# Transformer layer on 8 cores: identity loaded with the first token tile, two token tiles projected per value weight quarter, output sums placed between the maxima

**Trace summary.** The page is one execution under the profiler, slowest core; times in us unless marked ns, Lnnn a source line. Parts: engine busy times, 40 slices in busy tenths (PEclk is TensorE's granted clock), DMA queues, the critical chain, the costliest instruction groups (busy, mean ns, idle before and its releaser), DMA issues.

```text
span 356.8 us, 6095 instructions; the slowest of 8 cores (354.5 to 356.8 us)
## 1 busy us (share of the span) xinstructions
PE 332.8 (93%) x2116; PEld 295.5 (83%) x2116; DVE 246.7 (69%) x457; ACT 213.0 (60%) x369; POOL 133.2 (37%) x117
## 2 busy tenths in 40 slices
PE   2799999999999999999978999899999999999991
PEld 1488888888898888898867787799999999999980
DVE  4486144546566756868787859899988686778555
ACT  2432154566465657777978957568877566576322
POOL 0649369725365552759867412400000000000002
PEclk9989999999999999999999999999999999999996
DMA  6993488939467283898989251999999999830003
GB/s 203 321 316 112 104 194 227 200 122 190 124 140 188 78 178 99 208 254 210 187 258 306 116 178 57 300 323 328 350 344 335 342 355 328 290 130 2 0 3 122
DMA packets 25276, 72.43 MB, mean 203 GB/s; under 512 B 3429, under 2 KB 8693, under 8 KB 22550
## 3 DMA queue, kind: packets, MB, share of 16 engines
q1 hardware_dynamic: 25242, 71.99, 68.1%
HBM read 64.64 MB, written 7.42 MB: 202 GB/s over the span
## 4 chain that ended last, share of the span: by engine, by line
PE 76%; DVE 8%; issue 7%; ACT 3%; DMA 3%; POOL 1%; SPq 1%; DVEq 0%; ACTq 0%; POOLq 0%
PE bank L635 23%; PE bank L464 17%; PE bank L440 12%; PE bank L672 10%; PE bank L588 5%; PE bank L569 4%; DMA wv_raw<-in_w_v 3%; PE bank L561 3%; DVE probs L1028 2%; ACT pt_hi L777 2%; DVE o_lo L1016 1%; PE bank L511 1%; DVE o_t L1043 1%; PE bank L473 1%; ACT probs L770 1%
## 5 line engine op out<-in xcount | busy, mean ns | idle before, releaser
L1217 POOL TENSOR_TENSOR rstd<-var_eps,neg_half 128x1 f32<-128x1 f32 x10 | 5.7, 573 | 145.3 <-DVE var_eps L899 129.9
L1053 DVE TENSOR_TENSOR pt_lo<-bank,pt_hi 128x256 fp32r<-128x256 f32 x64 | 35.5, 558 | 25.1 <-ACT pt_hi L777 23.8
L983 DVE TENSOR_REDUCE w_max<-gu_raw 128x1 f32<-128x1024 int32 (+1 forms) x44 | 51.9, 1184 | 0.0
L794 ACT ACTIVATE gu_hi<-gu_raw 128x1024 fp32r<-128x1024 int32 (+1 forms) x44 | 45.2, 1035 | 8.7 <-DMA gu_raw<-in_w_gu 8.6
L635 PE MATMUL bank<-yt_hi,gu_hi 128*128 128x256 f32 x344 | 48.2, 283 | 0.3 <-ACT yt_hi L806 0.3
L635 PE MATMUL bank<-yt_lo,gu_hi 128*128 128x256 f32 x344 | 48.3, 283 | 0.0
L635 PEld LDWEIGHTS bank<-yt_hi,gu_hi 128*128 128x128 f32 x344 | 45.4, 191 | 2.1 <-issue 0.6
L1028 DVE CUSTOM_DVE_ANT_0 probs<-bank,mask 128x256 f32<-128x256 f32 x64 | 33.0, 553 | 19.4 <-PE bank L561 19.4
L635 PEld LDWEIGHTS bank<-yt_lo,gu_hi 128*128 128x128 f32 x344 | 44.3, 192 | 0.0
L770 ACT ACTIVATE probs<-probs,neg_max 128x256 f32<-128x256 f32 x64 | 37.6, 613 | 9.2 <-DVE neg_max L1028 7.7
L1244 POOL TENSOR_TENSOR w_lo<-w_raw,w_hi 128x1024 fp32r<-128x1024 f32 x16 | 38.6, 2410 | 1.3
(11 more groups left out here) (108 smaller groups left out, 669.5 us busy)
## 6 DMA issues: line engine op xcount, KB each, us to landing
gu_raw<-in_w_gu SPq DMA_DIRECT2D x21, 1024.0 KB, 11.8
wd_raw<-in_w_down SPq DMA_DIRECT2D x22, 512.0 KB, 13.1
w_raw<-in_w_qk SPq DMA_DIRECT2D x16, 512.0 KB, 5.9
k_stack<-qk_dram SPq DMA_DIRECT2D x24, 256.0 KB, 7.3
wv_raw<-in_w_v SPq DMA_DIRECT2D x8, 512.0 KB, 11.7
qk_dram<-qk_parts SPq DMA_DIRECT2D x16, 256.0 KB, 3.0
wo_raw<-in_w_out SPq DMA_DIRECT2D x8, 512.0 KB, 6.8
q_stack<-qk_dram SPq DMA_DIRECT2D x24, 128.0 KB
```

The source lines that it names most:

```text
L794: nc.scalar.activation(gu_hi[j % GU_RING][at], gu_raw[n][at], ACT.Copy).then_inc(gu_hi_ready, 1)
L983: nc.vector.tensor_reduce(w_max[:, 3 * j + w:3 * j + w + 1], src, AX.XY if w < 2 else AX.X, ALU.max, apply_absolute_value=True).then_inc(s ...
```

**Old kernel.**

| | before |
|---|---|
| time, median of 3 runs | 358.55 us (357.81 to 395.4) |
| the profiled execution's own time | 358.55 us |
| its span (slowest core, core 1) | 356.8 us |
| spans of the 8 cores | 354.5 to 356.8 us |
| granted clock, mean, core 1 | 0.988 |
| TensorE busy | 332.8 us (93%) |
| VectorE, ScalarE, GpSimd busy | 246.7, 213.0, 133.2 us |
| moved by DMA | 72.43 MB, 203 GB/s |
| TensorE's share of the chain that ended last | 76% |

**Computes.**

```python
def _layernorm(x, eps=1e-05):
    m = jnp.mean(x, axis=-1, keepdims=True)
    v = jnp.var(x, axis=-1, keepdims=True)
    return (x - m) / jnp.sqrt(v + eps)

def attention(x, w_qkv, b_qkv, w_out, b_out):            # 32 heads of 32
    q, k, v = jnp.split(jnp.einsum('bsd,od->bso', x, w_qkv) + b_qkv, 3, axis=-1)
    scores = jnp.einsum('bqhd,bkhd->bhqk', q, k) / math.sqrt(32)
    scores = scores + slopes[:, None] * positions[None, :]   # ALiBi
    scores = where(causal, scores, -1e9)
    out = jnp.einsum('bhqk,bkhd->bqhd', softmax(scores), v)
    return jnp.einsum('bsd,od->bso', out, w_out) + b_out

def ffn(x, w_gate, s_gate, w_up, s_up, w_down, s_down):  # int32 weights, 2752 wide
    g = jnp.einsum('th,ih->ti', x, w_gate.astype(x.dtype)) * s_gate
    u = jnp.einsum('th,ih->ti', x, w_up.astype(x.dtype)) * s_up
    return jnp.einsum('ti,hi->th', silu(g) * u, w_down.astype(x.dtype)) * s_down

x = x + _layernorm(attention(_layernorm(x), ...))
return x + _layernorm(ffn(_layernorm(x), ...))
```

**Patch.**

- The first token tile and the identity are one array of 128 x 1152 and come in one transfer instead of three; GpSimd copies the identity to its own place. The buffer grows, so the other token tiles move by 512 bytes.
- The second token tile is loaded after the first quarter of the value weights (before, after the third).
- TensorE runs matmuls on a zeroed buffer ahead of the first transposes and at two places behind them (26, 4 and 8 of 128 x 256). Their results are never read.
- The second tile is transposed after the second weight quarter of the first tile, and its value matmuls are interleaved with those of the first: 4, 4, then transposes, 10 of the first tile, 16 of the second, 6 of the first, 4 of the second, the transposes of the third, 4 of the second.
- The orders of ScalarE, VectorE and GpSimd in this stage follow. GpSimd fills the ones of both value buffers, takes low weight quarters after the second tile is normalised, and starts on the query and key weights once all four tiles are normalised, two before the first split of a projection instead of three.
- In the turns of the projections the next weight load is issued ahead of the spill of the item.
- In the steps before 24 the output sum stands between the first and the second maximum; in later steps it stays behind both.

```diff
--- before.py
+++ after.py
@@ -50,6 +50,7 @@
 EARLY = 2
 RAW, GU_RING, WD_RING, H_RING = 6, 4, 8, 8
 LAG, LATE = 2, 8
+FIRST_WARM = (26, 4, 8)
 KEEP_WARM = (18, 2)
 EPS = 1e-5
 SCALE = HD ** -0.5
@@ -83,7 +84,7 @@
 
 
 def build(nc, x, mask_in, k_rows, q_rows, w_qk, w_v, b_qk, b_v, w_out, b_out,
-          w_gu, w_gu_last, w_down, s_gu, s_gu_last, s_down, ident_in, out):
+          w_gu, w_gu_last, w_down, s_gu, s_gu_last, s_down, x0, out):
     q_rows_dram = nc.dram_tensor("q_rows_dram", [GROUPS, 2, HPG * QW], F32, kind="Internal").ap()
     qk_dram = [[nc.dram_tensor(f"qk_dram{s}_{b}", [P, 2, w], F32, kind="Internal").ap() for b in range(2)]
                for s, w in enumerate((QW, SEQ))]
@@ -159,7 +160,8 @@
         o_hi_at = cursor[0]
         o_hi = sb("o_hi", [P, KC, QW], F32R)
         o_lo = sb("o_lo", [P, KC, QW], F32R)
-        x_in = [sb(f"x_in{t}", [P, DIM], F32, at=probs_at + 4 * KB * t) for t in range(TT)]
+        x0_ident = sb("x0_ident", [P, DIM + P], F32, at=probs_at)
+        x_in = [x0_ident[:, 0:DIM]] + [sb(f"x_in{t}", [P, DIM], F32, at=probs_at + 512 + 4 * KB * t)[:] for t in range(1, TT)]
         wv2_raw = sb("wv2_raw", [P, KC, N], F32, at=o_hi_at)
 
 
@@ -202,10 +204,10 @@
         gu_bank = bank[3:7]
         y_banks = [bank[5:7], [bank[7], bank[0]]]
 
-        c_in, ident_loaded, rows_in, rows_k = sem("c_in"), sem("ident_loaded"), sem("rows_in"), sem("rows_k")
-        const_ready, ones_ready, chain = sem("const_ready"), sem("ones_ready"), sem("chain")
+        c_in, ident_ready, rows_in, rows_k = sem("c_in"), sem("ident_ready"), sem("rows_in"), sem("rows_k")
+        const_ready, ones_ready, chain, zeros_ready = sem("const_ready"), sem("ones_ready"), sem("chain"), sem("zeros_ready")
         var_ready, rstd_ready = sem("var_ready"), sem("rstd_ready")
-        x0_loaded = [sem(f"x0_loaded{n}") for n in range(OH)]
+        x0_loaded = sem("x0_loaded")
         x_loaded = [sem(f"x_loaded{t}") for t in range(1, TT)]
         xn_ready, x_tr, xt_hi_ready, xt_lo_ready = sem("xn_ready"), sem("x_tr"), sem("xt_hi_ready"), sem("xt_lo_ready")
         wv_loaded = [sem(f"wv_loaded{k}") for k in range(KC // 2)]
@@ -310,14 +312,12 @@
                         sp.dma_start(dst[HD * piece:HD * piece + HD, :, :].bitcast(F32),
                                      qk_dram[s][b][:, part, :].rearrange("(h d) t -> d h t", d=HD)).then_inc(stacked[s][b], 16)
 
-            for n in range(OH):
-                sp.dma_start(x_in[0][:, n * N:(n + 1) * N], x[0:P, n * N:(n + 1) * N]).then_inc(x0_loaded[n], 16)
-            sp.dma_start(ident[:], ident_in).then_inc(ident_loaded, 16)
-            load_wv(0, KC // 2 - 1)
+            sp.dma_start(x0_ident[:], x0).then_inc(x0_loaded, 16)
+            load_wv(0, 1)
             for t in range(1, TT):
-                sp.dma_start(x_in[t][:], x[t * P:(t + 1) * P, :]).then_inc(x_loaded[t - 1], 16)
+                sp.dma_start(x_in[t], x[t * P:(t + 1) * P, :]).then_inc(x_loaded[t - 1], 16)
                 if t == 1:
-                    load_wv(KC // 2 - 1, KC // 2)
+                    load_wv(1, KC // 2)
             for n in range(RING):
                 load_wqk(n)
             sp.dma_start(bias_qk[:], b_qk).then_inc(c_in, 16)
@@ -333,9 +333,11 @@
             for b in range(2):
                 sp.dma_start(k_stack[b][3 * HD:3 * HD + 2, :, :].rearrange("p h t -> p (h t)").bitcast(F32),
                              k_rows_dram).then_inc(rows_k, 16)
+            load_wqk(RING)
             for item in range(PRE):
                 spill(item)
-                load_wqk(item + RING)
+                if item:
+                    load_wqk(item + RING)
                 gather(item)
 
             for m in range(HEADS):
@@ -343,9 +345,9 @@
                 item = (m + QK_LEAD) // ITEM_STEPS - 1
                 turn = m > 0 and m % ITEM_STEPS == 0 and item < 2 * GROUPS
                 if turn:
-                    spill(item)
                     if item + RING < 2 * GROUPS:
                         load_wqk(item + RING)
+                    spill(item)
                 c = m - WO_FIRST
                 if 0 <= c < KC:
 
@@ -418,15 +420,17 @@
 
         @block.tensor
         def _(pe):
-            pe.wait_ge(ident_loaded, 16)
-
             def values(half, t, first, last, dst):
 
                 order = [(pair, c) for pair in range(PASSES) for c in range(KC)]
+                if half == 0 and t < 2:
+
+                    order = [(pair, 2 * k + e) for k in range(KC // 2) for pair in range(2) for e in range(2)]
+                    order += [(2, 2 * k + e) for k in range(KC // 2) for e in range(2)]
                 if half == 0 and t == 0:
 
-                    order = [(pair, 2 * k + e) for k in range(KC // 2) for pair in range(2) for e in range(2)]
-                    order += [(2, 2 * k + e) for k in (0, 1, 3, 2) for e in range(2)]
+                    lows = order[4 * KC // 2:]
+                    order = order[0:12] + lows[0:2] + order[12:16] + lows[2:]
                 for r in range(first, last):
                     pair, c = order[r]
                     if half == 0 and pair < 2 and c % 4 == 0:
@@ -476,13 +480,29 @@
                         tr.then_inc(x_tr, 1)
 
 
+            def first_warm(count):
+                for _ in range(count):
+                    nc.tensor.matmul(proj_bank[0][:, 0:QW], q_stack[1][:, 0, 0:P], q_stack[1][:, 0, :], start=True, stop=True)
+
+            pe.wait_ge(zeros_ready, 1)
+            first_warm(FIRST_WARM[0])
+            pe.wait_ge(ident_ready, 1)
             transpose_x(0)
-            for t in range(TT - 1):
-                wait(pe, v_lo_ready, t - 1)
-                cut = VP // 2 if t else VP - KC // 2
-                values(0, t, 0, cut, v1_banks[t % 2])
-                transpose_x(t + 1)
-                values(0, t, cut, VP, v1_banks[t % 2])
+            first_warm(FIRST_WARM[1])
+            values(0, 0, 0, 4, v1_banks[0])
+            first_warm(FIRST_WARM[2])
+            values(0, 0, 4, 8, v1_banks[0])
+            transpose_x(1)
+            values(0, 0, 8, 18, v1_banks[0])
+            values(0, 1, 0, 4 * KC // 2, v1_banks[1])
+            values(0, 0, 18, VP, v1_banks[0])
+            values(0, 1, 4 * KC // 2, VP - KC // 2, v1_banks[1])
+            transpose_x(2)
+            values(0, 1, VP - KC // 2, VP, v1_banks[1])
+            pe.wait_ge(v_lo_ready, 1)
+            values(0, 2, 0, VP // 2, v1_banks[0])
+            transpose_x(3)
+            values(0, 2, VP // 2, VP, v1_banks[0])
             pe.wait_ge(xt_hi_ready, 2 * TT)
             pe.wait_ge(xt_lo_ready, 2 * TT)
             queries_keys(0, 0, QK)
@@ -730,11 +750,15 @@
                 nc.scalar.activation(qk_f[s][:], proj_bank[s][:, 0:w], ACT.Identity, bias=bias_qk[:, col:col + 1],
                                      scale=-SCALE if s == 0 else 1.0).then_inc(qk_out, 1)
 
-            for k in range(KC // 2):
-                if k < 2:
-                    x_high(0, k)
+            for k in range(2):
+                x_high(0, k)
                 split_wv(k)
-            for t in range(1, TT):
+            split_wv(2)
+            x_high(1, 0)
+            split_wv(3)
+            x_high(1, 1)
+            values_high(0, 0)
+            for t in range(2, TT):
                 for k in range(2):
                     x_high(t, k)
                 values_high(0, t - 1)
@@ -943,26 +967,34 @@
                 nc.vector.tensor_scalar(x_mean[:, t:t + 1], mean_var[:, norm % STATS, 0:1], 1.0, None, ALU.mult).then_inc(x_mean_ready, 1)
 
             nc.vector.memset(neg_half[:], -0.5).then_inc(const_ready, 1)
-            norm = statistics(halves_of(x_in[0]), [(loaded, 16) for loaded in x0_loaded])
+            def input_stats(t):
+                return statistics(halves_of(x_in[t]), [(x_loaded[t - 1] if t else x0_loaded, 16), ()])
+
+            def low_half_x(t, k):
+                low_half(x_banks[t % 2], xt_hi, xt_lo, t, k, xt_hi_ready, xt_lo_ready)
+
+            norm = input_stats(0)
             normalize(x_in[0], x_in[0], norm, xn_ready)
             keep_mean(norm, 0)
-            nc.vector.memset(v_st[0][:, :, :, 2, :].bitcast(F32), 1.0).then_inc(ones_ready, 1)
-            for t in range(TT):
-
-                if t + 1 < TT and t > 0:
-                    norm = statistics(halves_of(x_in[t + 1]), [(x_loaded[t], 16), ()])
-                low_rows(x_banks[t % 2], xt_hi, xt_lo, t, xt_hi_ready, xt_lo_ready)
-                if t == 0:
-                    norm = statistics(halves_of(x_in[t + 1]), [(x_loaded[t], 16), ()])
-                if t + 1 < TT:
-                    normalize(x_in[t + 1], x_in[t + 1], norm, xn_ready)
-                if t + 1 == TT - 1:
-                    keep_mean(norm, 1)
-                if t == 0:
-                    low_wv(0, KC // 2 - 1)
-                    nc.vector.memset(v_st[1][:, :, :, 2, :].bitcast(F32), 1.0).then_inc(ones_ready, 1)
-                if t >= 1:
-                    values_low(0, t - 1)
```

(49 more changed lines are left out.)

**Estimate beforehand.** The prediction took TensorE to bound the kernel nearly everywhere, unbroken from 16.50 us to the attention steps. From 358.55 us it took 2.8 for the start and 1.0 for the attention steps: 354.7 us, 8 in 10 between 352.4 and 357.6.

**After the run.** New time over old: 0.9954, so close to no change.

| | before | after |
|---|---|---|
| time, median | 358.55 us | 356.33 us (355.29 to 357.23) |
| ratio after to before | | 0.9954 [0.9941, 0.9967] |
| span, slowest core | 356.8 us (core 1) | 354.2 us (core 3) |
| spans of the 8 cores | 354.5 to 356.8 us | 351.4 to 354.2 us |
| TensorE busy, slowest core | 332.8 us | 337.4 us |

The change made the kernel 0.46% faster, 1.6 us by the ratio. The brackets behind a ratio are its 95% interval, from executions in which neither die ran at a lower clock than the other. The spans after fall into two groups: in each pair of cores (0 and 1, 2 and 3, 4 and 5, 6 and 7) one ends at 351.4 to 352.3 us and the other at 353.3 to 354.2 us.

What follows compares the result with a forecast made beforehand.

Steps and rivals of the forecast that it cites:

- the two places: Start of the kernel, 3.1 us gained less 0.3 for small waits, and the attention steps, 1.0 us gained.
- 16.50 us as the start of TensorE's unbroken work: Start: the last high quarter of the value weights, still fourth to land, is split then; TensorE's matmuls run unbroken afterwards.
- 2.8 us forecast: Gain at the start, up to the projections: 3.1 us from fewer and faster matmuls, less 0.3 us for small waits.
- 58 matmuls and 16 transposes at full clock, 15.1 us: TensorE's work from 16.50 us to the projections after the change, against 18.2 us before: 3.1 us gained.
- The two low matmuls that were to lie ahead of the stretch: Start: two low value matmuls would run before 16.50 us in idle time, leaving 58 of 60.
- let the filler matmuls hold the clock: Start: fillers keep TensorE at full speed, so value matmuls take 0.229 us each; eight took 0.43 each before.
- 1.0 us from adding the outputs between the two maxima: Attention steps before step 24: sum ready some 0.6 us sooner, returning 1.0 of TensorE's 1.6 us of waits.
- the prediction's rival: Clock falls again before 16.50 us and late second maximum stalls exponentials 0.2 us in 21 steps: ends at 360.6 us.
- The term of the sum that was mis-sized: Attention steps: of 1.6 us of waits 1.0 comes back, the rest going to the second maximum, 0.43 us later.

**Why the prediction was wrong.**

The forecast was 354.7 us, 3.85 us less than before; 1.6 (by the ratio) to 2.2 us (by the medians) came. The direction and the two places were right, the sizes were not. Of the 1.6 us some 0.9 is the start and 0.4 the attention steps, read from one execution of each kernel.

**Main cause: the first tile lands late on one core of each pair.** The prediction kept 16.50 us as the start of TensorE's unbroken work, because the last weight quarter still comes fourth, and put nothing down for a change in the first tile's arrival. This is the step that failed. The tile and the identity now come as one transfer of 590 KB, and the weight load behind it is issued at 1.18 us instead of 2.10. The first transposes began at 6.55 to 7.46 us before, and begin at 7.43 to 7.89 on four cores and at 9.20 to 9.94 on the other core of each pair. The statistics begin at 4.34 to 4.81 us on the early cores and at 6.11 to 6.86 on the late ones. The chain runs from that landing through the statistics, the inverse roots, the second tile and GpSimd's first low weight quarter to the matmuls, which are unbroken from 17.84 us on the slowest core and from 15.24 on core 0. So the last weight quarter isn't the gate on the early cores either: core 0 had split it by 15.06 us. From the start of the statistics to the projections every core takes 26.7 to 27.2 us, so a late landing goes through in full. The projections begin at 33.80 us on the slowest core, 31.19 on core 0 and 34.68 on the slowest core before. The metric is the slowest core, so of 2.8 us forecast 0.9 came.

**What shows it.** With the combined transfer kept and only the loads behind it issued 0.8 us later, the statistics began by 5.34 us on every core, the projections between 31.82 and 32.23 us, and the ratio was 0.9915 [0.9894, 0.9936] instead of 0.9954 [0.9941, 0.9967], some 1.4 us better. With the tile in two transfers and the identity in a third, all else as in the change, the projections began by 32.88 us and the ratio was 0.9921 [0.9899, 0.9944], whose interval just touches that of the change; that also issues the next load 0.9 us later. The kernel before with the combined transfer alone split into early and late cores in the same way and took 1.0021 [1.0003, 1.0039] of its time. It is thus the loads issued right behind that hold the transfer up on the late cores: core 1 had moved 998 KB when its 590 KB had landed, and the late core of that pair 829 KB with the delay. By the Trainium skill (DMA: Bandwidth & Descriptors, "Queues, rings and completion order"), transfers of one issuing engine need not complete in the order of issue. These numbers agree so far: some 400 KB of the later loads had moved before the first was complete.

**Why one core of a pair.** In the change, core 0 moved 346, 385 and 299 GB/s in the microseconds from 2 to 5, and core 1 157, 258 and 295. The Trainium skill (HBM Reference, "Specifications (TRN2)") says that the two cores of a domain share its bandwidth, about 358 GB/s each with both streaming; the early split here is far from even. It is not new with the change: in the kernel before, core 1 moved 342 and core 0 227 GB/s in the microsecond from 2 to 3, and the statistics, then on the first half of the tile, began at 3.37 to 3.40 us on one core of each pair and at 3.83 to 4.11 on the other, a lag of some 0.6 us; with the larger transfer and the earlier loads behind it the lag is some 1.9. With the delay the late core moved 161, 313 and 304 GB/s and the early one 309, 230 and 33: the late core gained when its neighbour fell silent, and the early core landed no sooner for having 305 KB less of its own behind it. That points to the neighbour's loads as a part of the cause. How much is theirs and how much the core's own following loads was not separated, as the delay moved both.

**The matmul count.** The prediction counted 58 matmuls and 16 transposes at full clock, 15.1 us. The chain has 60 and 16, in 17.84 to 33.80, 15.96 us. The two low matmuls that were to lie ahead of the stretch had waited for GpSimd's low quarter and began it. Its first 32 matmuls took 0.245 us each and the other 28 took 0.23, as forecast.

**The clock.** The prediction let the filler matmuls hold the clock. The unbroken stretch did run at the full level of 2.4 GHz, but without the 38 fillers it did so too, and the ratio was 0.9949 [0.9928, 0.997], not to be told from that with them: once the second tile's matmuls had moved ahead there was work enough in front of it. What the fillers bring is ahead of the stretch, some 0.6 us from the start of the statistics to the projections (27.4 us on average without, 26.8 with). On two of the four late cores they had ended 3 us before the first tile came, its transposes ran at the lower rate (1.94 us for eight instead of 1.06), and 0.45 us was lost.

**The attention steps.** The prediction expected 1.0 us from adding the outputs between the two maxima. The two waits of TensorE for the sum, 1.6 us, did go. But the stretch from the first scores to the gated layer shrank from 169.3 to 168.9 us, 0.4 us, on all cores but one; with the sum put back behind both maxima it was 169.3 to 169.4 again, and the ratio 0.9963 [0.9948, 0.9979]. Steps 17 and 21 got 1.23 us shorter together; 0.36 was given back in steps 18 and 22, and 0.46 in step 25, behind the return to the old order. In step 18 the transposes wait until VectorE has taken the low part of the head before out of their bank; this comes later because ScalarE's exponentials, which stand ahead of the high part, wait for the later second maximum. The exponentials waited 12.5 us in all instead of 5.0, but no step but these three got longer, so the prediction's rival, 0.2 us lost in each of 21 steps, did not come about; its mechanism did, in the 0.36 us of steps 18 and 22 and in a part of the 0.46 of step 25. The term of the sum that was mis-sized is what goes to the later second maximum: 0.6 of the 1.6 us was taken off for it, and all that is lost comes to 1.2. Core 1 of before, the slowest, spent 170.34 us there, with a gap of 0.92 us ahead of one step's scores that no other core had in this stretch. That gap is one reason why the profiled spans of the slowest cores lie 2.6 us apart (356.8 and 354.2), where all executions together give 1.6.

**What to carry to other kernels.**

When the first data gate everything, don't let the bulk loads start right behind them: moving the next issue by 0.8 us was worth 0.4% here, while merging three transfers into one cost 0.2% by itself, as it pulled the bulk loads ahead; merged with the next issue held back, and not merged, did equally well (0.9915 and 0.9921). Read the landing on every core and not only on one, for the slowest core sets the time and half of the cores may show the gain in full. A wait that an engine loses is worth what the steps around it lose: compare step lengths, as the wait may come back one step later inside the busy time of another group of instructions.

**What the hardware showed that was not expected.**

The same transfer of 590 KB took, from issue to first use, 3.5 to 4.1 us on one core of each pair and 5.3 to 6.3 us on the other, in all four pairs of the change, of the run with the sum behind both maxima and of the kernel before with the combined transfer alone. In the run without fillers it was 3.7 to 4.4 and 5.1 to 5.5 us. Which core of a pair is the early one differs from run to run.

On core 3 of the change the fillers ended 3.0 us before its tile came; the granted clock was 0.50 from 9.57 to 11.50 us, over the eight transposes that followed, which took 1.94 us instead of 1.06. On core 5 the gap was 4.2 us, the transposes still took 1.06 us, and the first pair of value matmuls behind them 1.19 instead of 0.70: the clock fell later there. Without fillers the record shows a granted clock of 1.00 from the start, while the first eight transposes took the same 1.94 us: before an engine's first work the recorded clock did not tell how fast that work would run.
